# Graph kernel on one core: SAGE bias in the weight, first layer with features on the partitions, row bound in a register

## The chip, the cores and the metric

The kernel runs on one core of one Trainium2 chip. The number that counts is the device time of one execution in microseconds (us), as the median of a few runs. The core has TensorE (PE; PEld is its weight load), VectorE (DVE), ScalarE (ACT), GpSimd (POOL) and SyncE (SP, which only issues transfers here). Each takes its instructions in order and waits on semaphores.

## The reference, cut to what matters

50000 rows of 128 features, 12500 edges sorted by target.

```python
# _layernorm and _layer_norm: (x - mean) / sqrt(var + 1e-5), the second also * gamma + beta
def gnn(x, edge_attr):
    agg = segment_sum(edge_attr, dst)
    h = concat([x, agg, u])
    h = _layer_norm(relu(h @ W1 + b1), g1, be1)
    h = _layer_norm(relu(h @ W2 + b2), g2, be2)
    return h @ W3 + b3
def sage(x, W_l, b_l, W_r):
    out = segment_mean(x[src], dst) @ W_l.T + b_l + x @ W_r.T
    return out / max(norm(out), 1e-12)          # per row
x = _layernorm(x + gnn(x, edge_attr))
h = relu(sage(relu(sage(x, W_l0, b_l0, W_r0)), W_l1, b_l1, W_r1))
out = _layernorm(x + h)
```

## The kernel before

Rows go in groups of 512: 128 partitions by J = 4 rows of F = 128 features. An "edge" group holds rows that are the target of an edge, gathered by index; there are 25 of them (EG). There are 97 full "node" groups and a tail. A setup prepares weights and lists; then two phases follow, with a barrier between them.

**Phase 1** takes 123 groups: node, node, edge, 25 times over, then nodes only. It is software-pipelined by hand: in round i every engine does one stage of several groups, the newest i, the oldest i - 9, and the order of a round is the order of the text of each engine's `body`. Where six rounds repeat, `run_phase` turns them into a loop with register waits (rounds 84 to 119, nodes only, are the last such loop).

The stages of a group n are these, with the PSUM bank that each uses:

- round n: PE turns x (line 623, bank 0), ACT copies it to `xT` (706);
- n+1: PE multiplies by W1 (595 puts the bias into bank 1 as a product of a row of ones, 598 adds four products with `xT` as the stationary operand, 601 those of the edge sums); ACT writes relu to `r1` (712), rows on the partitions;
- n+2: PE turns `r1` into bank 3 (612), ACT copies that to `r1T` (701), DVE takes mean and variance of `r1` (789, `row_stats`, recorded under 758);
- n+3: PE multiplies by W2 (586, bank 2), DVE scales and adds the bias into `z2` (806), ACT does the relu in place (724);
- n+4: DVE statistics of `z2` (796), PE turns it into bank 3 (658), ACT copies (729, `r2`);
- n+5: PE multiplies by W3 (630, bank 4), DVE adds the residual (815), and takes statistics;
- n+6: POOL subtracts the mean (899) and multiplies by the inverse deviation (902) into `x1`. In round n+3 POOL had added a bias to the residual (907);
- n+7, n+8, nodes only: PE turns `x1` (677), ACT copies to `x1T` (734), PE multiplies by W_r0 (636 puts the bias, 638 the products, banks 5 and 6), ACT squares and sums each row (741);
- n+9: DVE puts a floor under the sum (792), ACT takes the root (695), ACT writes `h1` (718).

Each round has one root of all variances on ACT (691), and one reciprocal of all roots on DVE (799), which every scaling of that round needs. Edge groups add on DVE a scan over the edge features (831, from bank 1, where PE turned them in line 669) and the compares of a search (837, 841, 842), and on POOL four indirect loads (877).

**Phase 2** has 148 groups: nodes, then node and edge ("EARLY") in turn, nodes, then the 25 edge groups again ("LATE"). PE turns rows (1025), adds the bias (1058) and the products (1060, 1063). Once the node rows are stored, POOL scatters the LATE groups to the output, 100 indirect stores (1228).

The three biases lie in `bias_rows` as bf16 in three parts, prepared on DVE in the setup (419 to 428).

## Time and profile before

| | us |
|---|---|
| median of 3 runs | 1333.9 (1331.41 to 1334.45) |
| the profiled execution, its own time | 1334.77 |
| its span, first to last instruction | 1332.9 |
| busy: PE, PEld | 1166.3, 1048.7 |
| busy: DVE, ACT, POOL | 1029.9, 1036.5, 829.2 |
| setup | 0 to 31 |
| phase 1 | 31 to 809 |
| phase 2 | 809 to 1332.9 |
| of it, scatter of the LATE groups | from 1193.6 |

Busy time is the union of an engine's instructions. In a timeline row stand the start, the duration, engine, line, operation, what is written and read, and in brackets the idle time before it with what ended that. The distance from one start to the next on an engine that has no idle time is what an instruction costs it (its slot); durations are longer, as neighbours overlap.

### The profile page before, as it was taken

How to read it: one execution, taken by the hardware profiler on the slowest of the kernel's cores; microseconds unless marked ns; L12 is line 12 of the kernel's file. 1: busy time of each engine (PE TensorE's matmuls, PEld its weight loads, DVE VectorE, ACT ScalarE, POOL GpSimd, SP SyncE). 2: the span in 40 equal slices, each digit the busy share in tenths (PEclk: the TensorE clock that was granted, in tenths of full speed). 3: DMA queues.
4: the chain of work that ended last, by engine and by line, in shares of the span. 5: the costliest groups of instructions: out<-in, count | busy, mean ns of one | idle time of the engine just before them, and what ended most of it. 6: DMA issues, size and time to landing. Idle time of an engine off the chain costs nothing. (4 is left out here: it accounts for less than half of the span.)

```text
span 1332.9 us, 36879 instructions
## 1 busy us (share of the span) xinstructions
PE 1166.3 (87%) x9261; PEld 1048.7 (79%) x9286; DVE 1029.9 (77%) x3186; ACT 1036.5 (78%) x4093; POOL 829.2 (62%) x847
## 2 busy tenths in 40 slices
PE   1499999999999999999999976999898898999900
PEld 1499999999999999999999975888776666688700
DVE  3499999999999999878877763888767777799910
ACT  0267877777887778999999995888789999988820
POOL 1457778777878775655555555667517775017775
PEclk9899999999999999999999997999999999999955
DMA  2424444444444433433444326888889999887510
GB/s 74 160 90 140 146 152 139 148 140 140 151 147 141 147 121 120 143 134 128 141 142 138 127 109 201 272 269 268 257 279 321 327 327 315 278 281 241 176 46 30
DMA packets 139093, 236.63 MB, mean 178 GB/s; under 512 B 20010, under 2 KB 34925, under 8 KB 138888
## 3 DMA queue, kind: packets, MB, share of 16 engines
q1 hardware_dynamic: 126216, 210.89, 47.4%
q0 software_dynamic: 12800, 24.85, 7.2%
q8 instruction: 31, 0.51, 0.2%
q14 instruction: 46, 0.38, 0.1%
HBM read 140.44 MB, written 96.54 MB: 178 GB/s over the span
## 5 line engine op out<-in xcount | busy, mean ns | idle before, releaser
L899 POOL TENSOR_TENSOR x<-v,ln_raw 128x512 f32<-128x512 f32 x123 | 128.9, 1048 | 175.2 <-DVE inv L799 168.1
L758 DVE BATCH_NORM_STATS2 ln_raw<-results 128x6 f32<-128x256 f32 x492 | 182.7, 419 | 5.4 <-ACT results L712 5.4
L1060 PE MATMUL bank<-wbuf,x1T 128*128 128x128 f32 x1184 | 182.8, 277 | 0.0
L1060 PEld LDWEIGHTS bank<-wbuf,x1T 128*128 128x128 f32 x1184 | 170.6, 194 | 7.7 <-issue 0.3
L907 POOL TENSOR_TENSOR xb<-xg,bias 128x512 f32<-128x512 f32 x123 | 161.5, 1313 | 6.0 <-PE bank L623 5.8
L1228 POOL DMA_INDIRECT out_dram<-results,out_idx x100 | 98.3, 983 | 102.3 <-ACT results L1107 72.5
L1094 ACT ACTIVATE junk<-bank 128x128 f32<-128x128 f32 x592 | 159.3, 305 | 0.0
L598 PE MATMUL bank<-wbuf,results 128*128 128x128 f32 x984 | 143.8, 277 | 0.0
L806 DVE SCALAR_TENSOR_TENSOR results<-bank,inv,bias 128x128 f32<-128x128 f32 x492 | 138.5, 344 | 5.7
L815 DVE SCALAR_TENSOR_TENSOR v<-bank,inv,xb 128x128 f32<-128x128 f32 x492 | 137.8, 343 | 5.2 <-PE bank L630 2.2
L598 PEld LDWEIGHTS bank<-wbuf,results 128*128 128x128 f32 x984 | 137.5, 194 | 4.6
L902 POOL TENSOR_TENSOR x<-x,inv 128x512 f32<-128x512 f32 x123 | 128.1, 1041 | 18.6 <-POOL x L899 16.1
L1216 POOL DMA_INDIRECT results<-h_table,row_idx x100 | 99.7, 997 | 63.2 <-DMA out_dram<-x 33.0
L1094 ACT ACTIVATION_READ_ACCUMULATOR junk<-bank 128x1 f32 x592 | 137.4, 236 | 0.0
L630 PE MATMUL bank<-wbuf,r 128*128 128x128 f32 x984 | 130.3, 275 | 2.8 <-ACT r L729 2.8
L1025 PEld LDWEIGHTS bank<-identity,rows 128*128 128x128 f32 x592 | 74.0, 143 | 74.2 <-issue 63.1
L586 PE MATMUL bank<-wbuf,results 128*128 128x128 f32 x984 | 130.4, 275 | 1.5 <-DVE results L806 1.5
L1070 PE MATMUL bank<-xg,identity 128*128 128x512 f32 x246 | 126.9, 599 | 3.2 <-DVE bank L1133 3.2
L877 POOL DMA_INDIRECT xg<-in_x_dram,idx_now x100 | 102.6, 1026 | 40.5 <-POOL idx_now L887 21.5
L1193 POOL DMA_INDIRECT ea<-x_table,idx_now x100 | 100.2, 1002 | 44.2 <-issue 22.0
L630 PEld LDWEIGHTS bank<-wbuf,r 128*128 128x128 f32 x984 | 119.5, 192 | 3.4 <-ACT r L729 3.2
L586 PEld LDWEIGHTS bank<-wbuf,results 128*128 128x128 f32 x984 | 119.7, 192 | 2.0 <-issue 1.7
(183 smaller groups left out, 3210.0 us busy)
## 6 DMA issues: line engine op xcount, KB each, us to landing
x_table<-x SPq DMA_DIRECT2D x122, 256.0 KB, 2.0
h_table<-results SPq DMA_DIRECT2D x122, 256.0 KB
rows<-h_table SPq DMA_DIRECT2D x122, 256.0 KB
xg<-x_table SPq DMA_DIRECT2D x122, 256.0 KB
xg<-in_x_dram SPq DMA_DIRECT2D x97, 256.0 KB, 2.6
out_dram<-x SPq DMA_DIRECT2D x97, 256.0 KB
inv_count<-inv_line SPq DMA_DIRECT2D x27, 256.0 KB, 3.9
rows<-x_table SPq DMA_DIRECT2D x25, 256.0 KB
```

What stands on the lines that cost most here:

```text
L586: mm = pe.matmul(bank[2][:, j * F:(j + 1) * F], r1T[:, n % 2, j * F:(j + 1) * F], w2c, start=True, stop=True)
L598: mm = pe.matmul(to, xT[:, n % 2, j * F:(j + 1) * F], w1x, start=False, stop=j == J - 1 and not edge)
L630: mm = pe.matmul(bank[4][:, j * F:(j + 1) * F], r2[:, n % 2, j * F:(j + 1) * F], w3c, start=True, stop=True)
L758: ins = V.bn_stats(ln_raw[:, at.i % 2, layer, pair, :], row_pair(of, pair))
L806: ins = V.scalar_tensor_tensor(out=z2[:, n % 2, j, :], in0=bank[2][:, j * F:(j + 1) * F], scalar=inv[:, par, j:j + 1], in1=bias2[:, :], op ...
L815: ins = V.scalar_tensor_tensor(out=v3[:, n % 2, j, :], in0=bank[4][:, j * F:(j + 1) * F], scalar=inv[:, par, 4 + j:5 + j], in1=xb[:, n % 3 ...
L899: Q.tensor_tensor(x1[:, n % 3], v3[:, n % 2], on_rows(ln_part(1 - at.i % 2, 1)[:, 2]), ALU.subtract).then_inc(x1_centred, 1)
L902: Q.tensor_tensor(x1[:, n % 3], x1[:, n % 3], on_rows(inv[:, at.i % 2, 8:12]), ALU.mult).then_inc(x1_done, 1)
L907: Q.tensor_tensor(xb[:, n % 3], xg[:, n % 6], bias3[:, :, :], ALU.add).then_inc(xb_done, 1)
L1060: mm = pe.matmul(zb[:, j * F:(j + 1) * F], x1T[:, n % 2, j * F:(j + 1) * F], wr, start=False, stop=j == J - 1 and k not in EDGES)
L1070: pe.matmul(bank[2 + n % 6][:, :], identity[:, :], xg[:, n % 6].rearrange("p j f -> p (j f)"), start=False, stop=True, skip_group_check=Tr ...
L1094: nc.scalar.activation(junk[:, j, :], bank[2 + n % 6][:, j * F:(j + 1) * F], ACT.Square, accum_out=ssq[:, n % 2, j:j + 1]).then_inc(ssq_re ...
```

## The change

- **SAGE bias.** The input rows x1 of this product are normalised, so their features sum to zero. Now (b_l0 - sum of the row of W_r0) / 128 is added to every weight of a row (`lift`), and 1 is added to each feature of the normalised rows when ACT copies them (734; in phase 2 line 1087, for EARLY groups alone, else 0 is added). Then the product contains the bias. The bias product goes away in line 636 (98 times) and for 25 EARLY groups in line 1058. These copies become activations with the function Copy and a bias, where plain copies stood.
- **First layer.** W1 is the stationary operand and `xT` streams, 512 columns in one product, so bank 1 holds features on the partitions. The relu on ACT adds `b1_col`, one value for each partition, and writes `r1T` (three buffers) directly. The bias product of line 595 (123 times) and the copy of line 701 (123 times) go away. PE still turns the result into bank 3; DVE takes the statistics of layer 1 from bank 3, and now after the scaling of `z2`. The turning of `z2` (658) waits for these statistics, as it goes into the same bank.
- **Order on DVE.** A round began with the statistics of layer 1, the floor (792), statistics of layer 2, reciprocal, `z2`, residual, statistics. Now: statistics of layer 2, floor, reciprocal, `z2`, statistics of layer 1, residual, statistics.
- **Relu of layer 2.** In rounds from 84 on (`after_edges`) DVE does it between the statistics of layer 1 and the residual, instead of ACT in line 724.
- **Bound register.** The bound of the indirect transfers is loaded into a register once for each block; before, each of the 300 issues loaded it.
- The setup has as many weight transfers as before (19): two columns in place of two broadcast rows. The bf16 parts are made for one bias instead of three.

```diff
-                    pe.transpose(bank[0][:, i * F:(i + 1) * F], raw[:, 2 + i, :], identity[:, :])
+                link(V.tensor_reduce(lift[:, 1:2], raw[:, 2, :], mybir.AxisListType.X, ALU.add))
+                link(V.tensor_scalar(lift[:, 2:3], lift[:, 0:1], lift[:, 1:2], 1.0 / F, ALU.subtract, ALU.mult))
+                V.tensor_scalar(raw[:, 2, :], raw[:, 2, :], lift[:, 2:3], None, ALU.add).then_inc(prep_v, 1)
...
-                        pe.matmul(bank[1][:, :], ones3[:, :], on_all(bias_rows[:, 2]), start=True, stop=False)
-                        for j in range(J):
-                            to = bank[1][:, j * F:(j + 1) * F]
-                            mm = pe.matmul(to, xT[:, n % 2, j * F:(j + 1) * F], w1x, start=False, stop=j == J - 1 and not edge)
+                        mm = pe.matmul(bank[1][:, :], w1x, xT[:, n % 2, :], start=True, stop=not edge)
+                        if edge:
+                            mm = pe.matmul(bank[1][:, :], w1e, aggT[:, (n % 6) // 3, :], start=False, stop=True)
...
-                            mm = pe.transpose(bank[3][:, j * F:(j + 1) * F], r1[:, n % 2, j, :], identity[:, :])
+                            mm = pe.transpose(bank[3][:, j * F:(j + 1) * F], r1T[:, n % 3, j * F:(j + 1) * F], identity[:, :])
...
-                        at.wait(pe, r1T_done, lambda i: min(i - 1, L1))
+                        at.wait(pe, ln1_raw, lambda i: min(i - 1, L1))
...
-                        nc.scalar.copy(r1T[:, n % 2, :], bank[3][:, :]).then_inc(r1T_done, 1)
...
-                        nc.scalar.activation(r1[:, n % 2].rearrange("p j f -> p (j f)"), bank[1][:, :], ACT.Relu).then_inc(r1_done, 1)
+                        nc.scalar.activation(r1T[:, n % 3, :], bank[1][:, :], ACT.Relu, bias=b1_col[:, :]).then_inc(r1_done, 1)
...
-                        nc.scalar.copy(x1T[:, n % 2, :], bank[0][:, :]).then_inc(x1T_done, 1)
+                        nc.scalar.activation(x1T[:, n % 2, :], bank[0][:, :], ACT.Copy, bias=1.0).then_inc(x1T_done, 1)
...
+                    n = at.i - 2
+                    if S.kind(n) is not None:
+                        at.wait(dve, r1_turned, lambda i: i - 1)
+                        row_stats(at, 0, bank[3][:, :].rearrange("p (j f) -> p j f", j=J), ln1_raw)
+                    n = at.i - 3
+                    if S.kind(n) is not None and after_edges(at):
+                        at.wait(dve, z2_done, lambda i: i - 2)
+                        V.tensor_scalar(z2[:, n % 2], z2[:, n % 2], 0.0, None, ALU.max).then_inc(r2_done, 1)
...
-                                             bounds_check=N - 1, oob_is_err=False).then_inc(xd_in[e], 16)
+                                             bounds_check=last_row, oob_is_err=False).then_inc(xd_in[e], 16)
...
-                        pe.matmul(zb[:, :], ones3[:, :], on_all(bias_rows[:, b]), start=True, stop=False)
+                        if k != EARLY:
+                            pe.matmul(zb[:, :], ones3[:, :], on_all(bias_rows[:, :]), start=True, stop=False)
```

DVE's queue in the loop of rounds 84 to 119, from the start of a round (BN_STATS are the statistics, `results` here is the space of `r1` or `z2`, x3 three more of the same), before:

```order
L758 BN_STATS ln_raw<-results 128x6 [waits r1_done]
L758 BN_STATS ln_raw<-results 128x6
L73 REGISTER_ALU
L792 TENSOR_SCALAR var<-ssq 128x4 [waits ssq_done]
L758 BN_STATS ln_raw<-results 128x6 [waits r2_done]
L758 BN_STATS ln_raw<-results 128x6
L799 RECIPROCAL inv<-std 128x16 [waits std_done]
L806 SCALAR_TENSOR_TENSOR results<-bank,inv,bias 128x128 [waits z2_turned,y2_ready,inv_done]
L806 SCALAR_TENSOR_TENSOR results<-bank,inv,bias 128x128 x3
L73 REGISTER_ALU [waits xb_done,y3_ready]
L815 SCALAR_TENSOR_TENSOR v<-bank,inv,xb 128x128 [waits x1_done]
```

The same place in the changed kernel:

```order
L759 BN_STATS ln_raw<-results 128x6 [waits r2_done]
L759 BN_STATS ln_raw<-results 128x6
L73 REGISTER_ALU
L793 TENSOR_SCALAR var<-ssq 128x4 [waits ssq_done]
L796 RECIPROCAL inv<-std 128x16 [waits std_done]
L803 SCALAR_TENSOR_TENSOR results<-bank,inv,bias 128x128 [waits z2_turned,y2_ready,inv_done]
L803 SCALAR_TENSOR_TENSOR results<-bank,inv,bias 128x128 x3
L73 REGISTER_ALU
L759 BN_STATS ln_raw<-bank 128x6 [waits r1_turned]
L759 BN_STATS ln_raw<-bank 128x6
L813 TENSOR_SCALAR results<-results 128x512 [waits z2_done]
L73 REGISTER_ALU [waits xb_done,y3_ready]
```

The floor (TENSOR_SCALAR on `var`) now stands right before the reciprocal, with no statistics between them; the statistics of layer 1 moved behind `z2`, and read a bank; the relu (L813) is new.

PE's queue in a node round, from the product with W_r0 to the turning for layer 1, before:

```order
L636 MATMUL bank<-bias_rows,ones 128x512 [waits h1_done,x1T_done]
L638 MATMUL bank<-wbuf,x1T 128x128 x4
L658 MATMUL bank<-identity,results 128x128 [waits r1T_done,r2_done]
L658 MATMUL bank<-identity,results 128x128 x3
L677 MATMUL bank<-identity,x 128x128 [waits xT_done,x1_done]
L677 MATMUL bank<-identity,x 128x128 x3
L586 MATMUL bank<-wbuf,results 128x128 [waits z2_done,r1T_done]
L586 MATMUL bank<-wbuf,results 128x128 x3
L595 MATMUL bank<-bias_rows,ones 128x512 [waits r1_done,xT_done]
L598 MATMUL bank<-wbuf,results 128x128 x4
L612 MATMUL bank<-identity,results 128x128 [waits r2T_done,r1T_done,r1_done]
```

and in the changed kernel:

```order
L645 MATMUL bank<-wbuf,x1T 128x128 [waits h1_done,x1T_done]
L645 MATMUL bank<-wbuf,x1T 128x128 x3
L665 MATMUL bank<-identity,results 128x128 [waits ln1_raw,r2_done]
L665 MATMUL bank<-identity,results 128x128 x3
L684 MATMUL bank<-identity,x 128x128 [waits xT_done,x1_done]
L684 MATMUL bank<-identity,x 128x128 x3
L598 MATMUL bank<-wbuf,results 128x128 [waits z2_done,r1_done]
L598 MATMUL bank<-wbuf,results 128x128 x3
L607 MATMUL bank<-results,wbuf 128x512 [waits r1_done,xT_done]
L620 MATMUL bank<-identity,results 128x128 [waits ln1_raw,r2T_done,r1_done]
```

Both products with `bias_rows` are gone, the four of W1 are one, and the turning of `z2` (L658 before, L665 now) waits for `ln1_raw`, DVE's statistics of layer 1 of the same round.

## Rows read from the trace of the kernel before

**Rows 1.** Busy by stretch: us, PE, PEld, DVE, ACT, POOL (instructions); clock, DMA, GB/s.

```profile
198.31:453.14 254.83, 251.12 (x2270) 243.62 (x2283) 232.08 (x729) 200.00 (x645) 203.58 (x196) 1.00 0.44 144
548.16:755.46 207.30, 207.30 (x1804) 204.46 (x1802) 165.11 (x577) 199.55 (x721) 119.41 (x108) 1.00 0.40 136
850.00:950.00 100.00, 97.16 (x713) 82.58 (x712) 84.46 (x211) 84.25 (x423) 70.11 (x84) 1.00 0.88 273
```

**Rows 2.** The same for line 799 alone, one reciprocal (on DVE) a round.

```profile
198.31:453.14 254.83, 9.87 (x42) 1.00 0.44 144
548.16:755.46 207.30, 8.54 (x36) 1.00 0.40 136
```

**Rows 3.** Timeline of PE in one round of the node loop.

```profile
629.80 0.38 PE L636 MATMUL bank<-bias_rows,ones 96*128 96x512 bf16 x1
630.02 1.05 PE L638 MATMUL bank<-wbuf,x1T 128*128 128x128 f32 x8
630.91 0.60 PE L658 MATMUL bank<-identity,results 128*128 128x128 f32 x4
631.35 0.60 PE L677 MATMUL bank<-identity,x 128*128 128x128 f32 x4
```

**Rows 4.** Timeline of DVE in the same round, from its reciprocal.

```profile
628.84 0.24 DVE L799 RECIPROCAL inv<-std 128x16 f32<-128x16 f32 x1
629.11 1.13 DVE L806 SCALAR_TENSOR_TENSOR results<-bank,inv,bias 128x128 f32<-128x128 f32 x4
630.15 1.11 DVE L815 SCALAR_TENSOR_TENSOR v<-bank,inv,xb 128x128 f32<-128x128 f32 x4
631.30 0.77 DVE L758 BATCH_NORM_STATS2 ln_raw<-v 128x6 f32<-128x256 f32 x2
631.99 0.75 DVE L758 BATCH_NORM_STATS2 ln_raw<-results 128x6 f32<-128x256 f32 x2
```

**Rows 5.** Timeline of ACT and DVE in one of phase 1's last rounds.

```profile
792.89 0.60 ACT L734 COPY x1T<-bank 128x512 f32<-128x512 f32 x1
...
793.36 0.32 ACT L741 ACTIVATE junk<-bank 128x128 f32<-128x128 f32 x1
...
794.37 0.37 ACT L691 ACTIVATE std<-ln_raw,eps 128x12 f32<-128x12 f32 x1
...
794.58 0.17 DVE L792 TENSOR_SCALAR var<-ssq 128x4 f32<-128x4 f32 x1 [0.77 <-ACT junk L741]
...
794.78 0.21 ACT L695 ACTIVATE std<-var 128x4 f32<-128x4 f32 x1
795.02 0.25 DVE L799 RECIPROCAL inv<-std 128x16 f32<-128x16 f32 x1 [0.27 <-ACT std L695]
```

**Rows 6.** Timeline of POOL in the round of rows 3 and 4.

```profile
629.66 1.05 POOL L899 TENSOR_TENSOR x<-v,ln_raw 128x512 f32<-128x512 f32 x1 [2.19 <-DVE inv L799]
630.89 1.04 POOL L902 TENSOR_TENSOR x<-x,inv 128x512 f32<-128x512 f32 x1 [0.18 <-POOL x L899]
```

**Rows 7.** Timelines of POOL and DVE at three compares of the edge search, line 837.

```profile
177.54 1.04 POOL L902 TENSOR_TENSOR x<-x,inv 128x512 f32<-128x512 f32 x1 [0.18 <-POOL x L899]
...
178.34 0.52 DVE L837 TENSOR_SCALAR steps<-src_row,pivot 128x512 bf16<-128x512 int32 x1
...
451.42 0.47 DVE L837 TENSOR_SCALAR steps<-src_row,pivot 128x512 bf16<-128x512 int32 x1
...
469.59 1.58 DVE L837 TENSOR_SCALAR steps<-src_row,pivot 128x512 bf16<-128x512 int32 x1
469.61 1.28 POOL L907 TENSOR_TENSOR xb<-xg,bias 128x512 f32<-128x512 f32 x1
```

**Rows 8.** Line 1151, statistics read from a bank: ns min/median/max of one.

```profile
L1151 DVE BATCH_NORM_STATS2 bn<-bank x123: 417/424/433, 826.2 to 1274.3; 128x6 f32<-128x256 f32 x123
```

**Rows 9.** Line 1228, the scatter: ns min/median/max, first and last start (us).

```profile
L1228 POOLq MOVE  x100: 29/29/29, 1192.8 to 1305.5; - x100
L1228 POOL DMA_INDIRECT out_dram<-results,out_idx x100: 977/982/1026, 1193.6 to 1321.2; - x100
```

More of the change, by code:

```diff
@@ L167, in build @@
                                  for i in range(3)]
-        bias_wide, bias_tmp = [spare[:, (12 + 3 * i) * F:(15 + 3 * i) * F].rearrange("p (w f) -> p w f", w=3) for i in range(2)]
+        bias_wide, bias_tmp = [spare[:, (12 + i) * F:(13 + i) * F] for i in range(2)]
         centre = spare[:, 18 * F:19 * F]
-        bias_part = spare[:, 19 * F:19 * F + 9 * F // 2].bitcast(BF16).rearrange("p (a w f) -> p a w f", a=3, w=3)
+        bias_part = spare[:, 19 * F:19 * F + 3 * F // 2].bitcast(BF16).rearrange("p (a f) -> p a f", a=3)
         w1u = sb("w1u", [D_U, F])
@@ L236, in build @@
         early = wide[:, 0:10 * G].rearrange("p (b r n) -> p b r n", b=5, r=2)
-        xT, r1T = [early[:, b] for b in range(2)]
-        r1, z2, h1 = [early[:, b].rearrange("p r (j f) -> p r j f", j=J) for b in (2, 3, 4)]
+        xT = early[:, 0]
+        r1T = early[:, 1:3].rearrange("p b r n -> p (b r) n")
+        z2, h1 = [early[:, b].rearrange("p r (j f) -> p r j f", j=J) for b in (3, 4)]
         h1e = wide[:, 0:3 * G].rearrange("p (r j f) -> p r j f", r=3, j=J)
@@ L376, in _ @@
                 pe.wait_ge(weights_in, W_LOADS)
-                for i in range(4):
+                for i in range(1, 4):
                     pe.transpose(bank[0][:, i * F:(i + 1) * F], raw[:, 2 + i, :], identity[:, :])
                 pe.wait_ge(prep_v, 2)
-                pe.matmul(bank[1][:, 0:F], u_wide[:, :], w1u[:, :], start=True, stop=True)
+                pe.transpose(bank[0][:, 0:F], raw[:, 2, :], identity[:, :])
+                pe.matmul(bank[1][:, 0:F], w1u[:, :], u_wide[:, :], start=True, stop=True)
                 pe.matmul(bank[2][:, 0:F], centre[:, :], scaled[:, 0, :], start=True, stop=True)
@@ L696, in body @@
                         ins.then_inc(std_done, 1)
-                    n = at.i - 2
-                    if S.kind(n) is not None:
-                        at.wait(act, r1_turned, lambda i: i - 1)
-                        at.wait(act, y2_ready, lambda i: i - 3)
-                        nc.scalar.copy(r1T[:, n % 2, :], bank[3][:, :]).then_inc(r1T_done, 1)
                     n = at.i
@@ L721, in body @@
                     n = at.i - 3
-                    if S.kind(n) is not None:
+                    if S.kind(n) is not None and not after_edges(at):
                         at.wait(act, z2_done, lambda i: i - 2)
@@ L785, in body @@
                         V.tensor_copy(part[2], left).then_inc(parts_ready, 1)
-                    n = at.i - 2
-                    if S.kind(n) is not None:
-                        at.wait(dve, r1_done, lambda i: i - 1)
-                        row_stats(at, 0, r1[:, n % 2], ln1_raw)
-                    if S.kind(at.i - 9) in NODES:
-                        at.wait(dve, ssq_done, lambda i: J * S.upto(i - 9, *NODES))
-                        V.tensor_scalar(var[:, par, 12:16], ssq[:, (at.i - 9) % 2, :], NORM_EPS * NORM_EPS, None, ALU.max).then_inc(var_done, 1)
                     n = at.i - 4
@@ L796, in body @@
                         row_stats(at, 1, z2[:, n % 2], ln2_raw)
+                    if S.kind(at.i - 9) in NODES:
+                        at.wait(dve, ssq_done, lambda i: J * S.upto(i - 9, *NODES))
+                        V.tensor_scalar(var[:, par, 12:16], ssq[:, (at.i - 9) % 2, :], NORM_EPS * NORM_EPS, None, ALU.max).then_inc(var_done, 1)
                     if at.i >= 3:
@@ L1086, in body @@
                         at.wait(act, product, lambda i: up(i - 2))
-                        nc.scalar.copy(x1T[:, n % 2, :], bank[0][:, :]).then_inc(rowsT_done, 1)
+                        nc.scalar.activation(x1T[:, n % 2, :], bank[0][:, :], ACT.Copy,
+                                             bias=1.0 if S2.kind(n) == EARLY else 0.0).then_inc(rowsT_done, 1)
                     n = at.i - 2
```

57 lines of the change are left out of this document (29 added, 28 removed).

## The prediction

> **What bounds the kernel now.** I read the busy time of the engines by stretch first, then one round engine by engine, since a share over the whole span mixes phases. In the node loop (548.16 to 755.46 us) TensorE is busy for the whole 207.30 us, at full granted clock, and ScalarE for 199.55 [rows 1]. The 36 reciprocals there are 36 rounds [rows 2], so a round is 5.76 us. In the node-and-edge stretch 42 rounds, 14 triples, take 254.83 us, 18.20 a triple; PE lacks 3.71 us of it, .27 a triple, and DVE is busy for 232.08, 16.58 a triple [rows 1, 2]. So phase 1 is PE's, with DVE close behind where edges are, ACT where they are not. In the early part of phase 2 (850 to 950) PE is again busy for 97.16 of 100 us, the DMA engines for 88%. The end is POOL's: the 100 indirect stores start at 1193.6, and the last at 1321.2, one each 1.289 us [rows 9]. They wait for the stored node rows, so what is won ahead of them moves the end one for one, and nothing in the change makes the stores themselves shorter.
>
> **Node loop, PE.** The change takes two bias products out of a round. From the start of line 636 to that of 638 is .22 us (629.80 to 630.02) [rows 3]; 595 is the same shape. The four products with W1 become one over the same 512 columns; I take .03 off for the three weight loads and starts (0 to .1 would be possible). PE's sum is 5.76 - .44 - .03 = 5.29, call it 5.3. If nothing else comes late, that is .46 a round.
>
> **Node loop, ACT.** The copy 701 goes, the relu 724 goes to DVE, and a Copy with bias is taken at the price of the copy. Two of 512 columns are some .9 us off an engine that was busy 5.54 us a round (199.55 / 36) [rows 1]. ACT is no longer near the bound.
>
> **Node loop, DVE.** It was busy 4.59 us a round (165.11 / 36). Its queue must now hold this, from one reciprocal to the next: to `z2` .27 (628.84 to 629.11), `z2` 1.04 (to 630.15) [rows 4], statistics of layer 1 .68 (a pair of 758 in a row costs 631.99 - 631.30 = .69), the relu R, the residual 1.15 (630.15 to 631.30), two more pairs of statistics .69 and .68, and then floor and reciprocal. Until now a pair of statistics stood between the floor and the reciprocal; with nothing between them the trip floor, ACT's root, reciprocal lies bare: 794.58 to 795.02, .44 [rows 5]. Sum 4.95 + R. The layer-1 statistics now read a bank: 424 ns for one [rows 8], where pairs from SBUF have a mean duration near .38 each (.75 and .77 for two) [rows 4], so nothing to .04 an instruction. For R the nearest row is the compare in line 837, one operand in SBUF, 512 columns, .47 us when nothing is in its way [rows 7]; as a slot I take .38. DVE's round is then 5.33.
>
> **Node loop, the ring.** The longest path goes through three engines. The turning of `z2` for layer 3 must now wait for the layer-1 statistics of the same round (the reader before of bank 3 was ACT's copy, earlier in the round); behind it in PE's queue is the turning of x1, behind that in ACT's queue the copy, the four squares, the root. From the reciprocal: .27 to `z2`, 1.04, the statistics as long as they run .77 [rows 4], .05 to PE, four turnings .60 [rows 3], .04 to ACT, its copy 729 a slot of .47, the copy 734 again .47 (792.89 to 793.36), the squares 1.01 (793.36 to 794.37), the root's place .41 (794.37 to 794.78) with the last root ending at .21, .03 to the reciprocal [rows 5]: 5.37. PE's weight load ahead of the turning and small waits are not in the rows; I put .13 on them (0 to .3) and take 5.5. That is above PE's 5.3 and DVE's 5.33. The gain is .26 x 36 = 9.4 us, of 16.6 (.46 x 36) that PE alone would give.
>
> **Does the relu meet POOL?** A DVE instruction of this kind can be shut out while POOL works: the compare at 178.34 ended .28 after POOL's multiplication (177.54 + 1.04 = 178.58), and that at 469.59 lasted 1.58, past the end of POOL's 1.28 [rows 7]. POOL's subtraction starts .82 after the reciprocal (629.66 - 628.84) and ends at 1.87; the multiplication starts at 2.05 [rows 4, 6]. The relu is issued at .27 + 1.04 + .68 = 1.99, inside a gap of .18 us. If it gets in there, POOL waits for it and nobody waits for POOL. I take that it does, with .06 us to spare. That is the weakest step, and the first rival lives on it.
>
> In sentences that the sum can do without: the Trainium skill, "SBUF — State Buffer", section "Who interferes with whom", has it that a tensor_scalar in a two-port mode and GpSimd share an exclusive lock, and who issues first holds it for the whole instruction. The trace agrees at 178.34; at 469.59 the compare stood even through an instruction that POOL began later [rows 7]. The Trainium skill, "VectorE: DVE Perf Modes", section "The TRN2 errata — SBUF-src ops pay a fixed extra latency per instruction", tables a smaller fixed part for SBUF to SBUF (58 cycles) than for PSUM to SBUF (120), .065 us apart by its figures (an estimate); two statistics from a bank would put the relu at 2.12, past the gap, and the node loop at the first rival's price. The trace speaks rather against it: .424 from a bank, about .38 from SBUF [rows 4, 8], which gives .09 more at most for two and .03 past the gap at worst.
>
> **Edge stretch** (rounds to 83). PE's sum is 18.20 - .27 - 5 x .22 = 16.8 (three products of 595, two of 636). DVE's own is 16.58, to which the bare trip adds about .36 in two of three rounds: 17.3. The ring of the node loop holds here too, and the compare 837 may land on POOL's addition 907, as it did at 469.59, 1.1 us more than its .47 [rows 7]; the price is 0 to 1.2 a triple. Ends 16.9 and 18.5, value 17.8, as DVE and POOL are already near the bound (203.58 us of POOL) [rows 1]. That is .4 a triple, over 23 to 25 triples 9 us. Rounds 78 to 83 give .26 each, in with that.
>
> **Last rounds of phase 1**, 120 to 125. Here POOL starts .32 after the reciprocal, and the relu falls inside the multiplication: about .5 us in five rounds, +2.5, less what PE saves; net +1.
>
> **Phase 2.** Line 1058 goes for 25 groups, 25 x .22 = 5.5 at most. PE is busy 97% there, so most of it counts, but DMA at 88% is next [rows 1]; I take 5, and 1 back for 98 activations at .01 more than a copy (0 to .03): -4.
>
> **Bound register.** The load of a register in POOL's queue takes 29 ns, and the last is at 1305.5 where the last store is at 1321.2 [rows 9]: the sequencer runs twelve stores ahead. So 0; the other end is 100 x .029 = -2.9. Setup: as many transfers as before, a few small DVE instructions; 0, give or take 1.
>
> **Sum.** 1334.8 - 9.4 - 9 + 1 - 4 = 1313.4 for a profiled execution, whose time stood .9 over the median of before. I say 1313.
>
> **Rivals.** (1) *POOL's port shut in the node loop.* The relu is issued later than 2.05 after the reciprocal, finds POOL's multiplication running and waits for its end at 3.09: R is up to 1.03 + .35 = 1.38 instead of .38, DVE's round 6.33, and the loop +.57 x 36 = +20.5 instead of -9.4: 1343. It decides at 2.05 against my 1.99. For it: three small terms decide over .06 us, and rounds may shift against each other. Against it: a late relu would delay DVE's next things, but POOL also follows the reciprocal, so the distances are fixed, and all mean durations favour the gap. (2) *PE stays the bound.* The ring's waits are less than I think, the bare trip is hidden: -16.6 in the node loop, -1.1 x 23 = -25 with edges, -5.5 in phase 2, together 1334.8 - 47 = 1287.6. For it: PE is busy all the time now. Against it: ring and DVE by their rows come to 5.37 and 5.33, over 5.3. (3) *The relu is caught in some rounds and the edge stretch gives nothing*: a third of the 36 relus pay .8 (+9.6 against the forecast), edges +9, so 1332, no change or little. For it: 907 and 837 have met before [rows 7]. (4) *The bias product wasn't in the way*, PE only running ahead to wait: excluded in the node loop, where PE has no idle time.
>
> **Chances.** Forecast .50 (its own bounds 1306 to 1322, from the edge price and the ring's 0 to .3); port shut .19; PE-bound .13; partly caught .18, of which .05 lies within 0.2% of before, about what a measurement of this kernel can tell from no change. Faster by over 0.2%: .50 + .13 + .13 = .76; same .05; slower .19. The range reaches from near the PE-bound case, 1290, to the port-shut case, 1343.
>
> **What the changed profile would show.** Reciprocals of the node loop 5.5 us apart (5.3 if PE is the bound, 6.3 if the port is shut); line 665 on PE, the turning of `z2`, with idle time ahead of it that DVE's statistics end; the reciprocal with about .25 of idle time, ended by ACT's root, right behind the floor; line 813 lasting .47 (over 1 if shut out); triples of 17.8; in phase 2 a pair of groups .22 shorter; the stores still 1.289 us apart. I am wrong if line 813's mean is over .8, if PE has no idle time left in the node loop, or if triples keep their 18.2.

## The result, and the profile after

The changed kernel takes 1324.0 us (median of 5, 1322.57 to 1325.57) where the kernel before takes 1333.9 beside it: a ratio of 0.9932, interval 0.9921 to 0.9943. That is 9.9 us faster where 20.9 were forecast. The profiled execution has a span of 1323.8 us, 9.1 under that of before.

The distances between the reciprocals on DVE, one a round, say where the 9.1 us came from. A column beside them has the forecast's terms.

| stretch | before | after | difference | forecast |
|---|---|---|---|---|
| reciprocals of rounds 3 to 75 (nodes and edges) | 437.85 | 443.53 | +5.7 | about -9, with the next row |
| rounds 75 to 87 | 67.69 | 67.38 | -0.3 | |
| rounds 87 to 123 (node loop and first rounds behind it) | 207.20 | 198.39 | -8.8 | -9.4 |
| to the last round of phase 1 | 32.29 | 33.28 | +1.0 | +1 |
| phase 2 | 527.9 | 521.3 | -6.6 | -4 |

In whole pieces of the loops, a triple went from 18.20 to 18.55 us (17.8 forecast), a node round from 5.76 to 5.50 (5.5 forecast).

Busy time by stretch in the changed kernel, columns as in [rows 1]; the first and the last line answer to the first and the last of those rows, the one between covers 36 rounds from a reciprocal of the node loop on:

```profile
198.31:453.14 254.83, 234.47 (x1831) 197.42 (x1844) 239.01 (x714) 177.98 (x592) 194.99 (x193) 1.00 0.45 141
...
570.78:769.17 198.39, 197.36 (x1515) 172.54 (x1514) 181.31 (x613) 170.39 (x649) 127.02 (x108) 1.00 0.42 140
...
850.00:950.00 100.00, 96.74 (x705) 82.37 (x704) 86.15 (x211) 84.73 (x426) 71.15 (x86) 1.00 0.90 277
```

The same view for line 796, the reciprocal, alone, over 12 triples and over 33 node rounds (222.63 / 12 = 18.55, 181.55 / 33 = 5.50), answering to [rows 2]:

```profile
207.05:429.68 222.63, 8.81 (x36) 1.00 0.45 141
570.75:752.30 181.55, 8.36 (x33) 1.00 0.43 143
```

In the edge stretch PE's busy time fell by 16.7 us in 254.83, and DVE's rose by 6.9: PE no longer sets that stretch, and what it saves is idle time.

**One node round**, timeline of DVE, PE, ACT and POOL, in order of time, to hold against [rows 3 to 6]:

```profile
642.29 0.25 DVE L796 RECIPROCAL inv<-std 128x16 f32<-128x16 f32 x1 [0.27 <-ACT std L702]
...
642.58 1.13 DVE L803 SCALAR_TENSOR_TENSOR results<-bank,inv,bias 128x128 f32<-128x128 f32 x4
...
643.07 1.05 POOL L905 TENSOR_TENSOR x<-v,ln_raw 128x512 f32<-128x512 f32 x1 [1.74 <-DVE inv L796]
...
643.46 1.06 PE L645 MATMUL bank<-wbuf,x1T 128*128 128x128 f32 x8
...
643.62 0.76 DVE L759 BATCH_NORM_STATS2 ln_raw<-bank 128x6 f32<-128x256 f32 x2
...
644.29 0.41 DVE L813 TENSOR_SCALAR results<-results 128x512 f32<-128x512 f32 x1
644.30 1.30 POOL L908 TENSOR_TENSOR x<-x,inv 128x512 f32<-128x512 f32 x1 [0.18 <-POOL x L905]
...
644.52 0.63 PE L665 MATMUL bank<-identity,results 128*128 128x128 f32 x4
...
645.19 0.59 ACT L730 COPY r<-bank 128x512 f32<-128x512 f32 x1 [0.22 <-PE bank L665]
...
645.67 0.60 ACT L735 ACTIVATE x1T<-bank 128x512 f32<-128x512 f32 x1
...
647.16 0.35 ACT L698 ACTIVATE std<-ln_raw,eps 128x12 f32<-128x12 f32 x1
...
647.34 0.17 DVE L793 TENSOR_SCALAR var<-ssq 128x4 f32<-128x4 f32 x1
...
647.54 0.21 ACT L702 ACTIVATE std<-var 128x4 f32<-128x4 f32 x1
...
647.78 0.25 DVE L796 RECIPROCAL inv<-std 128x16 f32<-128x16 f32 x1 [0.27 <-ACT std L702]
```

The forecast's ring (a chain of waits that passes several engines and comes back to its own start one round later) can be followed here: reciprocal, `z2`, statistics (to 644.38), the turning 665, ACT's two copies, the squares (to 647.16), the roots, reciprocal: 5.49 us. PE's wait for the statistics lies inside the time shown for the products of line 645: from their start to the turning 665 there are 1.06 us, where there were .89 from 638 to 658 in [rows 3]. So PE looks busy, with no idle time named ahead of 665. The relu (813) is issued at 644.29, 2.00 after the reciprocal, and POOL's multiplication .01 later; the relu keeps its .41 and the multiplication is stretched to 1.30 from 1.04 [rows 6]. POOL waited and not the relu, by less than the .06 that the forecast had. Of the 36 relus of the loop 35 last .41 and the first .50; of the 42 in the kernel, five, in the unrolled rounds behind the loop, last .77 to .78:

```profile
L813 DVE TENSOR_SCALAR results<-results x42: 406/410/781, 556.3 to 781.8; 128x512 f32<-128x512 f32 x42
```

**The edge stretch**, the round that has the search's compare (its reciprocal is at 361.29) and the next, same view:

```profile
361.29 0.25 DVE L796 RECIPROCAL inv<-std 128x16 f32<-128x16 f32 x1 [0.27 <-ACT std L702]
...
361.57 1.13 DVE L803 SCALAR_TENSOR_TENSOR results<-bank,inv,bias 128x128 f32<-128x128 f32 x4
...
363.51 0.63 PE L665 MATMUL bank<-identity,results 128*128 128x128 f32 x4 [1.19 <-DVE ln_raw L759]
...
364.60 1.27 POOL L913 TENSOR_TENSOR xb<-xg,bias 128x512 f32<-128x512 f32 x1
...
365.11 1.04 DVE L842 TENSOR_SCALAR steps<-src_row,pivot 128x512 bf16<-128x512 int32 x1
...
366.74 0.23 DVE L796 RECIPROCAL inv<-std 128x16 f32<-128x16 f32 x1
...
369.70 0.60 PE L676 MATMUL bank<-identity,ea 128*128 128x128 f32 x4
...
370.55 1.26 DVE L836 TENSOR_TENSOR_SCAN aggT<-same,aggT,bank 128x512 f32<-128x512 f32 x1
...
371.87 1.12 PE L607 MATMUL bank<-results,wbuf 128*128 128x512 f32 x2 [0.24 <-DVE aggT L836]
```

Two things stand out. PE waits 1.19 us, once a triple, for the layer-1 statistics before it may turn `z2`. And the compare, which came 3.20 or 3.29 us after the reciprocal and .02 to .04 ahead of POOL's addition in the loops of before, is now behind the addition's start: with the statistics of layer 1 ahead of the residual it comes 3.82 after the reciprocal, the addition here 3.31 after. Its median rose from 472 ns to 1331, of 25:

```profile
L842 DVE TENSOR_SCALAR steps<-src_row,pivot x25: 468/1331/1422, 70.0 to 512.8; 128x512 bf16<-128x512 int32 x25
```

DVE has no idle time from 361.29 to the scan. Which of the two holds the triple was the question of the first experiments.

### The profile page after: what moved, and what is told of

The parts are those of the page before. It is cut to its first block and busy times, and to the rows that moved or that the text cites. A ratio compares the mean times of both kernels' runs of the same rounds, so it can differ in the third digit from the quotient of the medians.

```text
span 1323.8 us, 33956 instructions
## 1 busy us (share of the span) xinstructions
PE 1123.1 (85%) x8127; PEld 925.3 (70%) x8152; DVE 1060.4 (80%) x3231; ACT 966.9 (73%) x3928; POOL 834.1 (63%) x847
## 5 line engine op out<-in xcount | busy, mean ns | idle before, releaser
L708 ACT COPY results<-bank 128x512 f32<-128x512 f32 x123 | 72.1, 586 | 123.7 <-PE bank L631 123.7
L913 POOL TENSOR_TENSOR xb<-xg,bias 128x512 f32<-128x512 f32 x123 | 157.5, 1281 | 6.0 <-PE bank L631 6.0
L908 POOL TENSOR_TENSOR x<-x,inv 128x512 f32<-128x512 f32 x123 | 135.7, 1103 | 18.6 <-POOL x L905 16.0
L607 PE MATMUL bank<-results,wbuf 128*128 128x512 f32 x246 | 130.4, 612 | 17.3 <-DVE aggT L836 14.8
L598 PE MATMUL bank<-wbuf,results 128*128 128x128 f32 x984 | 130.4, 276 | 0.0
L883 POOL DMA_INDIRECT xg<-in_x_dram,idx_now x100 | 103.2, 1032 | 35.7 <-POOL idx_now L893 16.7
L598 PEld LDWEIGHTS bank<-wbuf,results 128*128 128x128 f32 x984 | 120.1, 192 | 0.0
L1115 ACT ACTIVATE x<-bank,nmean,inv 128x128 f32<-128x128 f32 x294 | 116.0, 484 | 0.5
```

Source lines behind the costliest of these rows:

```text
L598: mm = pe.matmul(bank[2][:, j * F:(j + 1) * F], r1T[:, n % 3, j * F:(j + 1) * F], w2c, start=True, stop=True)
L607: mm = pe.matmul(bank[1][:, :], w1x, xT[:, n % 2, :], start=True, stop=not edge)
L908: Q.tensor_tensor(x1[:, n % 3], x1[:, n % 3], on_rows(inv[:, at.i % 2, 8:12]), ALU.mult).then_inc(x1_done, 1)
L913: Q.tensor_tensor(xb[:, n % 3], xg[:, n % 6], bias3[:, :, :], ALU.add).then_inc(xb_done, 1)
```

## The experiments

Theory A: DVE's queue with its shut-out compare holds the edge stretch. Theory B: a ring does, through the turning of `z2` that waits for the layer-1 statistics, PE's queue behind it, the scan, and ScalarE. For the node loop the theory is the ring of the forecast. "Triple" is the mean of 12 triples, "node" that of 33 rounds, from the reciprocals; ratios are to the kernel before on the same chip. On the chip of e1 to e4 the kernel before took 1329.0 us, on the others 1333.1 to 1334.0, and the changed kernel itself did not run on it: their ratios do not compare with those of the other rows, and the argument rests on the triples and node rounds.

| kernel | median us | ratio (interval) | triple | node |
|---|---|---|---|---|
| changed, again (e5) | 1325.1 | 0.9934 (0.9920 to 0.9947) | 18.56 | 5.50 |
| e1 compare in DVE's gap | 1324.5 | 0.9964 (0.9951 to 0.9978) | 18.63 | 5.50 |
| e2 compare behind layer-1 statistics | 1325.7, one run | | 18.38 | 5.50 |
| e3 `z2` turned into bank 7 | 1318.3 | 0.9919 (0.9905 to 0.9933) | 18.56 | 5.28 |
| e4 e1 and e3 | 1316.4 | 0.9902 (0.9887 to 0.9916) | 18.50 | 5.28 |
| e6 layer-1 statistics ahead of `z2` | 1307.2 | 0.9804 (0.9791 to 0.9817) | 18.36 | 5.29 |
| e7 e6, compare behind `z2` | 1296.0 | 0.9717 (0.9703 to 0.9730) | 17.77 | 5.29 |
| e8 before, SAGE bias alone | 1312.2 | 0.9840 (0.9824 to 0.9856) | 17.77 | 5.54 |
| e9 floor first | 1338.0 | 1.0025 (1.0012 to 1.0038) | 18.49 | 5.79 |
| e10 relu on ScalarE | 1328.3 | 0.9955 (0.9939 to 0.9972) | 18.55 | 5.60 |
| e11 e7, relu on ScalarE | 1294.6 | 0.9700 (0.9686 to 0.9713) | 17.76 | 5.29 |
| e12 changed, bias products put back | 1329.5 | 0.9963 (0.9950 to 0.9977) | 18.71 | 5.51 |
| e13 before, bound register alone | 1328.1 | 0.9959 (0.9946 to 0.9973) | 18.31 | 5.76 |
| e14 e11, index copy a round earlier | 1290.2 | 0.9675 (0.9662 to 0.9688) | 17.76 | 5.29 |

### e1 and e2: the compare elsewhere

```diff
                         V.reciprocal(inv[:, par, :], std[:, par, :]).then_inc(inv_done, 1)
+                    if S.kind(at.i - 2) == "edge":
...
+                        V.tensor_scalar(steps[:, :], src_row[:, e, :], pivot[:, 0:1], None, ALU.is_ge).then_inc(steps_done, 1)
+                    if at.i >= 3:
                         at.wait(dve, inv_done, rounds)
```

> The compare of the edge search (line 842 of the changed kernel) is moved on DVE from behind the layer-3 statistics to the place between the reciprocal and z2, where DVE waits .27 us for its own reciprocal anyway and POOL has not begun its subtraction. Theory A (the edge stretch is DVE's, and this compare, shut out by POOL's addition, lasts 1.33 us instead of .47 in the median): a compare of about .47, a triple falls from 18.54 to about 17.6 us, the whole to 1300 to 1306 us. Rival B (the edge stretch is held by the turning of z2 that waits for the layer-1 statistics): triples stay at 18.5, 1324. Rival C (POOL shuts something else out in its place): compare short, triple about 18.2, 1316.

The compare took 485 ns in the median, DVE was busy 10.5 us less in the stretch of the first window (228.54), and the triple did not fall: 18.63. Theory A alone has fallen. In the timeline of e1, PE's waits moved up to where DVE's had been:

```profile
359.64 0.25 DVE L796 RECIPROCAL inv<-std 128x16 f32<-128x16 f32 x1 [0.27 <-ACT std L702]
...
359.81 0.49 DVE L801 TENSOR_SCALAR steps<-src_row,pivot 128x512 bf16<-128x512 int32 x1
...
360.21 1.12 DVE L809 SCALAR_TENSOR_TENSOR results<-bank,inv,bias 128x128 f32<-128x128 f32 x4
...
362.14 0.63 PE L665 MATMUL bank<-identity,results 128*128 128x128 f32 x4 [1.46 <-DVE ln_raw L759]
...
368.33 0.60 PE L676 MATMUL bank<-identity,ea 128*128 128x128 f32 x4
...
369.08 1.28 DVE L842 TENSOR_TENSOR_SCAN aggT<-same,aggT,bank 128x512 f32<-128x512 f32 x1 [0.39 <-PE bank L676]
```

From 362.14 on PE works without a pause to line 676, and now DVE waits for it (.39), where it had no idle time before. Reciprocal to scan is 9.44 us here and 9.26 in the changed kernel: two paths of nearly the same length, one of DVE's queue, one through PE. The compare had been taken off the first and put on the second, as `z2` stands behind it: `z2` begins .57 us after the reciprocal (359.64 to 360.21), where it was .28 (361.29 to 361.57).

> The same compare moved to behind the layer-1 statistics, 2.0 us after the reciprocal, while POOL's subtraction is in its last .14 us. Theory A with POOL's port: it waits about .1 to .2 and lasts about .6, and POOL's multiplication begins later by some .3; a triple of about 18.0 us, 1312. If the port were not what lengthens the compare, but the type or the columns, it would last the same 1.33 here and triples stay at 18.5.

Here the compare stands behind the statistics that PE waits for, so not on PE's path: 18.38, .18 less than the changed kernel. It was .70 long in the mean, so POOL's work beside it, not the type or the columns, made the 1.33. Most of what was gained on DVE was again taken by the other path. The gain is one of the steady triples only: over rounds 3 to 87 e2 takes 508.6 us, where the changed kernel takes 510.9 and (e5) 511.8, and e3, whose edge rounds are those of the changed kernel, 509.4; the one run is no faster than e5.

### e3 and e4: the ring in the node loop

```diff
-                        at.wait(pe, ln1_raw, lambda i: min(i - 1, L1))
+                        if not after_edges(at):
+                            at.wait(pe, ln1_raw, lambda i: min(i - 1, L1))
                         for j in range(J):
-                            mm = pe.transpose(bank[3][:, j * F:(j + 1) * F], z2[:, n % 2, j, :], identity[:, :])
+                            mm = pe.transpose(bank[7 if after_edges(at) else 3][:, j * F:(j + 1) * F], z2[:, n % 2, j, :], identity[:, :])
...
-                        nc.scalar.copy(r2[:, n % 2, :], bank[3][:, :]).then_inc(r2T_done, 1)
+                        nc.scalar.copy(r2[:, n % 2, :], bank[7 if after_edges(at) else 3][:, :]).then_inc(r2T_done, 1)
```

> In the rounds after the edges the turning of z2 goes to bank 7, which is free there, so it no longer waits for the layer-1 statistics of its round. Theory (a ring reciprocal, z2, statistics, PE's turning, ACT's copies and squares, roots sets 5.49 us a round): the idle time ahead of line 665 goes, a round falls to 5.33 to 5.38, DVE's own sum, -4 to -6 us in all: 1318 to 1320. Rival (DVE's queue alone sets 5.49): no change, 1324.

A round fell to 5.28, PE's own sum (5.3 in the forecast). So the wait for the statistics did set the 5.50, and DVE's 5.33 of the forecast was at least .05 too high.

> e1 and e3 together. If they act on different stretches, their gains add: 1295 to 1301 us. If the compare's place moves the node loop's start or the DMA queue takes phase 1's gain back in phase 2, it is less than the sum by some us.

The gains did not add up: as e1 gains nothing, e4 is e3 but for 2 us (0.9902 and 0.9919 have overlapping intervals), and not the 1295 to 1301 expected. Its triple of 18.50 beside e1's 18.63, with the same edge rounds, says how far such a figure can vary between two kernels; the changed kernel, e3 and e10 have 18.55 to 18.56.

### e5, e6 and e7: both limits at once

> The changed kernel itself once more, beside the others of this call, so that they can be compared on one chip. Every theory: 0.993 of before, triples of 18.54 and node rounds of 5.49 us.

It repeated: 0.9934, 18.56, 5.50.

```diff
                         V.reciprocal(inv[:, par, :], std[:, par, :]).then_inc(inv_done, 1)
+                    n = at.i - 2
+                    if S.kind(n) is not None:
+                        at.wait(dve, r1_turned, lambda i: i - 1)
+                        row_stats(at, 0, bank[3][:, :].rearrange("p (j f) -> p j f", j=J), ln1_raw)
+                    if at.i >= 3:
                         at.wait(dve, inv_done, rounds)
```

> The layer-1 statistics move on DVE from behind z2 to the place between the reciprocal and z2, so that the turning of z2 can begin 1.0 us after the reciprocal instead of 2.0, and the .27 us of waiting is filled. Theory B (a ring through this wait, PE's queue, the scan and ScalarE holds the edge stretch, with DVE's queue and its late compare beside it): PE's idle time ahead of line 665 (1.2 us a triple in the edge stretch) goes; the compare still meets POOL's addition, DVE's queue is .25 us a round shorter; a triple of about 17.8 us; node rounds at PE's 5.28, as with bank 7. Together 1324 - 17 - 7 = about 1300. Theory A (DVE's queue alone): a triple falls by 3 x .25 to 17.8 as well, node rounds to 5.28, but PE's idle time ahead of 665 stays. Rival C (the statistics wait for PE's turning in line 620, which ends after the reciprocal): DVE idle ahead of them, no gain in triples.

The node loop did what was expected (5.29, with no spare bank needed). In the edge stretch PE's wait ahead of 665 is gone from the list of waits; what waits there now is the product that needs the scan (line 607; total us, times, longest), and the compare is caught worse than ever:

```profile
PE bank L607 <- DVE aggT L837: 19.5, 14, 1.4
...
L843 DVE TENSOR_SCALAR steps<-src_row,pivot x25: 469/1540/1565, 69.9 to 506.1; 128x512 bf16<-128x512 int32 x25
```

So with the ring open, DVE holds the triple, 18.36, as e7 will show by moving the compare alone. The expected 17.8 was missed because the compare grew by .2, and the queue lost .38 a triple instead of .75: `z2`, which began .29, .26 and .33 us after the reciprocal in the three rounds of a triple (means from 200 to 440 us), now begins .78, .76 and 1.00 after it with .68 of statistics ahead of it.

> e6, and the compare of the edge search behind z2, 2.0 us after the reciprocal, out of the way of POOL's addition. Theory B with both limits co-bound: only now both paths are shorter, a triple of about 17.3 us and the whole at about 1290 (on a chip where the changed kernel takes 1324). Theory A alone: 17.1. If the compare there delays the layer-3 product and the scan more than it saves: no better than e6.

With the ring opened and the compare away from the addition a triple is 17.77, and 12 of them are 213.19 us in the window of line 796's 36 reciprocals:

```profile
200.79:413.98 213.19, 8.90 (x36) 1.00 0.47 148
```

The compare, moved in e2 for .18 of a triple, is worth .59 here (18.36 to 17.77), as the other limit is out of its way. Against the changed kernel e7 is 29 us faster on the same chip. The expected 17.3 was not reached. The compare is not free in its new place either: POOL's subtraction runs there, and it lasts .93 us in the median; PE still waits for the scan, .8 us once a triple. Which of the two holds 17.77 was not tested.

```profile
L815 DVE TENSOR_SCALAR steps<-src_row,pivot x25: 475/932/1207, 68.9 to 492.0; 128x512 bf16<-128x512 int32 x25
```

### e8 and e12: the two halves of the change

e8 is the kernel before with `W_r0` lifted, 1 added to the rows, and the bias products of 636 and of the EARLY groups gone; layer 1, DVE's order, the relu and the bound are as before.

> The kernel before with the SAGE bias folded into W_r0 alone: the bias products of lines 636 and 1058 (EARLY) go, layer 1, DVE's order and the relu stay as before. The forecast's terms: PE 5.76 - .22 = 5.54 a node round, where ScalarE's 5.54 is next: -.15 to -.22, -5 to -8 in the loop; edge triples -.44 at most, 17.8, -10; phase 2 -5 to -6. Together 1334 - 22 = 1312, which is better than the whole change. Rival: ScalarE takes over in the node loop at once (5.7) and the squares' ring in the edge stretch (-.2): 1322.

12 triples take 213.21 us, 17.77 each, .44 less than before, both bias products of a triple to the hundredth:

```profile
200.71:413.92 213.21, 8.49 (x36) 1.00 0.46 148
```

A node round lost .22 as well. This half alone, at 1312.2, beats the whole change by about 13 us. With no queue reordered, the products of .22 us did in phase 1 what their price says.

e12 puts the products back as work alone:

```diff
+                        pe.matmul(bank[5 + n % 2][:, :], ones3[:, :], on_all(bias_rows[:, :]), start=True, stop=True)
                         for j in range(J):
                             mm = pe.matmul(bank[5 + n % 2][:, j * F:(j + 1) * F], x1T[:, n % 2, j * F:(j + 1) * F], wr0,
```

> The changed kernel with the 98 and 25 bias products of the SAGE stage put back as work alone: each is computed and then overwritten by the first product, so only their time returns. That leaves the first layer's form, DVE's order and the relu as the change. By the ring theory: a node round rises to PE's 5.51, a triple by at most .22 (in the round of the search's products) to 18.6 to 18.8, phase 2 by 5 to 6: 1324 + 1 + 3 + 5.5 = 1333, no faster than before. If the two parts of the change added up as PE's time does, it would be 8 us faster than before (half of the forecast's gain): 1318.

5.51 and 18.71, as the ring has it, but 1329.5 and not 1333: phase 2 did not slow by the 5 us. In the changed kernel the node loop gets .01 us out of the bias products, and a triple .15 of .44.

### e9 and e10: floor and relu

```diff
+                    if S.kind(at.i - 9) in NODES:
+                        at.wait(dve, ssq_done, lambda i: J * S.upto(i - 9, *NODES))
+                        V.tensor_scalar(var[:, par, 12:16], ssq[:, (at.i - 9) % 2, :], NORM_EPS * NORM_EPS, None, ALU.max).then_inc(var_done, 1)
                     n = at.i - 4
                     if S.kind(n) is not None:
                         at.wait(dve, r2_done, lambda i: i - 3)
                         row_stats(at, 1, z2[:, n % 2], ln2_raw)
```

> The changed kernel with the floor (line 793) ahead of the layer-2 statistics again, so that the trip from the floor through ScalarE's root to the reciprocal lies beside them. The forecast priced the bare trip at .44 us of DVE's queue. If the ring of three engines sets the node round, it ends with ACT's squares, the floor, and then the later of the trip (.44) and the statistics (.68): 5.49 + .24 = 5.73 us a round, +9 in the loop. Edge stretch: about -.3 where DVE's queue holds (the round after the scan), +.2 in the round in which the floor waits for the squares: a triple of 18.4 to 18.6. Together about 1333. If instead DVE's queue were the bound in the node loop, it would be .27 shorter there: 5.2 to 5.3, 1316.

5.79 a round, where the ring said 5.73 and DVE's queue 5.2 to 5.3 (the whole 1338.0, where 1333 was expected). The bare trip of .44 us from floor to reciprocal is the cheaper choice, and it is not what the edge stretch lost (18.49).

> The changed kernel with the relu of layer 2 on ScalarE in all rounds, as before. Ring theory: in the node loop the relu on DVE stands behind the layer-1 statistics, off the ring, so a round stays at 5.49; on ScalarE it takes .5 of a time in which ScalarE waited for PE. Rounds 120 to 125 lose the blocked relu (.78 instead of .41): 5.62 falls to about 5.2. Together -1 to -2 of the changed kernel. If ScalarE's queue in front of its copy of z2 is full, a round rises by .1 to .3, +4 to +10.

A node round rose to 5.60, alternating between 5.49 and 5.68, and the waits of that stretch name the floor, which waited 18.6 us in 33 rounds for ScalarE's squares. So the relu on DVE earns .1 a round here; the ring passes through ScalarE and the relu is partly on it. That was the second of the two cases, at its lower end: .1 a round, and 3 us by the ratio.

### e11: the relu on top of e7

> e7 (layer-1 statistics ahead of z2, compare behind z2) with the relu on ScalarE in all rounds. Node rounds are PE's at 5.29 in e7; ScalarE would be busy 5.1 of it. Edge stretch as in e7. Rounds 120 to 125 fall from 5.62 to about 5.2: -2. If ScalarE's queue holds the round, 5.4 to 5.5 and +4 to +7 against e7.

With the layer-1 statistics early, the node loop is PE's, and the relu's place doesn't matter to it: 5.29. The rounds behind the loop gained 2.3 us, 0.9700 against 0.9717 with overlapping intervals.

### e13 and e14: phase 2

The chain that feeds the EARLY groups is one on POOL: for each, a copy of its indices, a wait for that copy, and four gathers. The gathers, first to last start, took 147.5 us before and 143.5 after; 147.3 in e8, without the bias products, and 143.2 in e12, with them. That pointed to the bound register. POOL in the first pairs of phase 2, before and after (timelines; line 1202 is the index copy before, 1211 after):

```profile
820.97 0.20 POOL L1202 COPY idx_now<-row_idx 128x4 int32<-128x4 int32 x1
...
821.96 1.01 POOL L1193 DMA_INDIRECT ea<-x_table,idx_now  x1 [0.79 <-POOL idx_now L1202]
```

```profile
817.70 0.19 POOL L1211 COPY idx_now<-row_idx 128x4 int32<-128x4 int32 x1
...
818.16 1.01 POOL L1202 DMA_INDIRECT ea<-x_table,idx_now  x1 [0.27 <-POOL idx_now L1211]
```

Between the copy and the first gather lie .79 us with the load of the bound in between, .27 without; in the looped rounds .87 and .81. A load that lasts 29 ns costs .52 where it stands behind this wait in an unrolled round, and .06 in a looped one. Two pairs of the loop before, 5.99 us apart:

```profile
851.82 1.01 POOL L1193 DMA_INDIRECT ea<-x_table,idx_now  x1 [0.87 <-POOL idx_now L1202]
...
857.81 1.01 POOL L1193 DMA_INDIRECT ea<-x_table,idx_now  x1 [0.87 <-POOL idx_now L1202]
```

> The kernel before with the bound register alone. Theory R (POOL's chain of index copy and four gathers paces the EARLY stretch of phase 2, and the load of the bound between the wait for the copy and the first gather lengthens it: idle .79 becomes .27 us in the unrolled rounds, .87 becomes .81 in the loop): the gathers take 143.5 us from first to last instead of 147.5, phase 1 is unchanged, the whole is 4 us (0.3%) faster: 1330 where before is 1334. Rival (the forecast's own: the load runs ahead and is free): no change, the EARLY stretch stays at 147.5.

The register alone: 0.9959, and 143.2 us for the gathers. Phase 1 kept its time (437.7 us from round 3 to 75). The 18.31 of the table comes from something else: in three of the loops of six rounds here one compare was shut out, and these took 37.0 to 37.1 us where the others beside them, and those of before, take 36.4. One that was shut out, and one that was not, each with the addition that POOL began .02 us later:

```profile
323.70 1.58 DVE L837 TENSOR_SCALAR steps<-src_row,pivot 128x512 bf16<-128x512 int32 x1
323.72 1.28 POOL L908 TENSOR_TENSOR xb<-xg,bias 128x512 f32<-128x512 f32 x1
...
360.75 0.46 DVE L837 TENSOR_SCALAR steps<-src_row,pivot 128x512 bf16<-128x512 int32 x1
360.77 1.58 POOL L908 TENSOR_TENSOR xb<-xg,bias 128x512 f32<-128x512 f32 x1
```

So a shut-out compare by itself costs a triple of the kernel before about .6 us, and the starts that the trace shows do not tell which of the two will be stretched when the lead is so small.

The list of all 100 gathers of e13 (ns min/median/max, first and last start):

```profile
L1195 POOL DMA_INDIRECT ea<-x_table,idx_now x100: 992/997/1090, 810.5 to 953.7; - x100
```

e14 moves the copy (its edit against e11; the copies of the first groups, not shown, go ahead of round 0):

```diff
-                    n = at.i + 5
+                    n = at.i + 6
                     if S2.kind(n) == EARLY:
...
                         Q.tensor_copy(idx_now[:, turn(n), :], row_idx[:, g, :]).then_inc(idx_copied, 1)
+                    n = at.i + 5
+                    if S2.kind(n) == EARLY:
                         at.wait(pool, idx_copied, lambda i: up(i + 5, EARLY))
                         gather(n, 0)
```

> e11 (1294.6 where before is 1334.0), with the index copy of the EARLY groups one round earlier on POOL, ahead of the second two gathers of the group before it, so that no gather waits for the copy just issued. Theory R: the idle .81 us behind the copy becomes .3, the pair of groups falls from 5.92 to about 5.45 where PE's own sum allows it, the stretch from 143.3 to 132 to 137: -6 to -11, 1284 to 1289. Rival (PE, 97% busy, or the DMA engines at 90% pace it): the gathers run ahead and wait elsewhere, 143, no change.

```profile
873.89 0.20 POOL L1216 COPY idx_now<-row_idx 128x4 int32 x1
874.37 1.01 POOL L1203 DMA_INDIRECT ea<-x_table,idx_now  x1 [0.28 <-issue]
...
L1203 POOL DMA_INDIRECT ea<-x_table,idx_now x100: 992/997/1167, 776.9 to 913.9; - x100
```

The gathers take 137.0 us instead of e11's 143.3, at the slow end of what was expected, and the kernel 1290.2, 3% faster than before and the fastest version here (the intervals of e14 and e11, on different chips, just touch). POOL, busy for 70% of the time by the profile, paced that stretch, beside a PE that was busy for 97%.

## Why the prediction was wrong, point by point

- **Node loop: right.** 5.5 us was forecast and 5.50 measured; the path was the ring, and e3 and e9 show it. The relu did slip in ahead of POOL, by .01 us where .06 was forecast.
- **Last rounds: right.** About +1 was forecast; from round 123 on it was +1.0, with five relus at .78 (.37 more than in the loop, where .5 was forecast).
- **Edge stretch: the step that failed.** The forecast wrote "Ends 16.9 and 18.5, value 17.8". The triple is 18.55. The ring "holds here too" was said, and its sum in this stretch was never made: by itself it comes to 18.2 to 18.4 (an estimate: 18.63 in e1 and 18.50 in e4, less the .28 that the compare adds to `z2`'s start there; e2 has 18.38). The shut-out compare was named with its price and put in the middle of its range; the forecast's own terms, 17.3 for DVE and 1.1 for the compare, give 18.4. That it would be shut out could have been counted: a pair of statistics, .68, now stood ahead of it, and it had been .02 to .04 us ahead of POOL's addition. Either alone holds the triple above the 18.20 of before (18.38 in e2, 18.36 in e6); with the ring opened and the compare moved (e7) it is 17.77. The miss is 14 to 15 us.
- **Phase 2, bias products: wrong.** -5 was forecast; the gathers' stretch fell by .2 in e8, and phase 2 as a whole by 1.2. PE's 97% was read as the bound, while POOL's chain of copy, wait and four gathers, 5.99 us a pair in the looped rounds before, was the period.
- **Bound register: wrong.** 0, with -2.9 as the other end, was forecast from the scatter, where the load does run ahead (the stores are 1.289 us apart in both kernels). It is worth about 4 us in the gathers, where it stood behind a wait (e13). The two misses nearly cancel: that phase 2's total came near the forecast, -6.6 for -4, is luck. Of phase 2's 6.6 us another 2.3 lie between the last gather and the first store (236.0 before, 233.7 after); the same kernel has 235.1 there in e5, so they are left open.
- **Rivals.** Port shut: did not happen, by .01 us in place of .06. PE as the bound: not this kernel, but e3, e6 and e7 are that case in the node loop (5.28 to 5.29). Partly caught and an idle edge stretch (1332): the nearest; the relus of the loop weren't caught, the compare was.

Of the forecast's signs these came: reciprocals 5.5 apart, .27 of idle time ahead of them, line 813 short (.41, where .47 was forecast), stores 1.289 apart. Idle time on PE ahead of line 665 did not come in the node loop. The profile has PE busy for 197.36 of 198.39 us there, close to the "no idle time left" that the text had named as what would make it wrong. The wait is there all the same: e3 takes it away and a round falls to 5.28, and e12 puts a product of .22 in front of it for .01. The triples of 17.8 did not come either; they did not even "keep their 18.2", the sign named against them, but rose. And the pairs of phase 2 became .06 shorter in the loop (5.99 to 5.93), by the register, not .22 by the products.

On the two pages cited: the port's rule (the Trainium skill, "SBUF — State Buffer", section "Who interferes with whom") agrees with the relu at 644.29, which was issued first, kept its .41, and stretched POOL's multiplication to 1.30. It agrees less well at leads of .02 us: the compare of e13 at 323.70 was issued first by the trace and lasted 1.58, the one at 360.75 kept .46. The fixed extra latency of reading a bank (the Trainium skill, "VectorE: DVE Perf Modes", section "The TRN2 errata — SBUF-src ops pay a fixed extra latency per instruction") did not put the relu past the gap: two statistics from the bank occupied .67 us (643.62 to 644.29), no more than two from SBUF in [rows 4].

## What to carry to other kernels

When an instruction is moved in one engine's queue, make the sum of every ring that passes its semaphore, in each stretch apart, and count at what distance from POOL's work each later instruction of that queue now falls; a stretch that is at two limits shows little when one is removed (here 0 to .2 us of a triple, and .8 with both), so test them together. An engine that is busy 97% need not be the bound beside one that is busy 70% in a fixed chain of waits: compare the chain's sum with the period. And try a change's parts apart: here one half was worth 21 us alone, and both halves together 8 on the same chip.

## What was not expected of the hardware

- A register load of 29 ns between a wait and the gather that it frees costs .52 us in unrolled rounds (.79 against .27 behind the index copy) and .06 in looped ones, while in the scatter, where nothing is waited for, it costs nothing.
- A compare of .47 us that is issued while POOL's addition of 1.27 runs ends about .28 after it: it lasts 1.54 when issued .01 or .02 behind the addition's start (e6), 1.33 at .22 and 1.04 at .51 (the changed kernel). Issued .02 to .03 ahead of the start, it either keeps its .47, and the addition lasts 1.58, or lasts 1.58 itself (both in e13 and in the kernel before).
